# Expert outputs added to their rows in memory by the scatter, with the output product copied by ScalarE

### What is the reference?

```python
def _L0_gnn_ref(x, w1, w2, w3, b1, b2, b3, edge_row, edge_col, edge_val):
    support = x @ w1
    trans = x @ w2 + b2
    gate = jax.nn.sigmoid(x @ w3 + b3)
    msgs = support[edge_col] * edge_val[:, None]
    agg = jax.ops.segment_sum(msgs, edge_row, num_segments=n)
    out = jax.nn.relu(agg + b1)
    return trans + gate * (out - trans)

def _L0_ffn_ref(x, Wg, W, V, W2):
    gate_logits = jnp.einsum('bsd,de->bse', x, Wg)
    topv, topi = jax.lax.top_k(gate_logits, K)          # K = 2
    w = jax.nn.softmax(topv, axis=-1)
    gw = jnp.sum(w[..., None] * jax.nn.one_hot(topi, E, dtype=x.dtype), axis=-2)
    y = jnp.zeros_like(x)
    for e in range(n_experts):
        h = jax.nn.silu(jnp.einsum('bsd,df->bsf', x, W[e])) * jnp.einsum('bsd,df->bsf', x, V[e])
        y = y + gw[..., e:e + 1] * jnp.einsum('bsf,fd->bsd', h, W2[e])
    return y

x = x + _L0_gnn_ref(_layernorm(x), w1, w2, w3, b1, b2, b3, src, dst, edge_weight)
x = x + _L0_ffn_ref(_layernorm(x)[None], Wg, W, V, W2)[0]
```

### What was edited?

The mixed rows go straight to the output's rows instead of to a tensor of their own, and the pages are gathered from there. The output scatter adds to what lies in memory. What it adds is the output product alone, which ScalarE copies from the bank; VectorE's addition is gone. In ScalarE's list the copy of a page stands behind the rounding copy two pages later, and the rounding copy of hT stands ahead of the sigmoid where it stood behind it. A page buffer is free to be loaded again once its rows are transposed, where before it was free after the addition.

```diff
-    x1_rows = nc.dram_tensor("x1_rows", (ROWS, D), F32, kind="Internal").ap()
...
-                sp.dma_start(x1_rows[u * P:(u + 1) * P, :], x1[b % X1_RING][:, :]).then_inc(x1_st[b % X1_RING], 16)
+                sp.dma_start(out[u * P:(u + 1) * P, :], x1[b % X1_RING][:, :]).then_inc(x1_st[b % X1_RING], 16)
...
             def load_page(s):
                 if s < PAGES:
-                    after(pool, out_rdy, s - PAGE_RING + 1)
+                    after(pool, pageT_ps, s - PAGE_RING + 1)
                     pool.indirect_dma_start(
-                        out=page_x[s % PAGE_RING][:, :], out_offset=None, in_=x1_rows,
+                        out=page_x[s % PAGE_RING][:, :], out_offset=None, in_=out,
...
                 pool.indirect_dma_start(
                     out=out, out_offset=bass.IndirectOffsetOnAxis(ap=row_of[:, s:s + 1], axis=0),
                     in_=page_out[s % 3][:, :], in_offset=None, bounds_check=ROWS - 1, oob_is_err=False,
+                    compute_op=ALU.add,
                 ).then_inc(out_st[s % 3], 16)
...
+            def experts_copy(s):
+                after(act_e, out_st[s % 3], 16 * (s // 3))
+                act_e.wait_ge(y_ps, s + 1)
+                nc.scalar.activation(page_out[s % 3][:, :], p_y[s % 2][:, :], ACT.Copy).then_inc(out_rdy, 1)
+
...
             for s in range(PAGES):
                 page_high(s + 2)
+                if s > 1:
+                    experts_copy(s - 2)
                 hidden_low(s + 1)
+                hT_high(s)
                 sigmoid(s + 1)
-                hT_high(s)
+            experts_copy(PAGES - 2)
+            experts_copy(PAGES - 1)
...
-            def residual(s):
-                after(dve, out_st[s % 3], 16 * (s // 3))
-                dve.wait_ge(y_ps, s + 1)
-                nc.vector.tensor_tensor(page_out[s % 3][:, :], p_y[s % 2][:, :], page_x[s % PAGE_RING][:, :],
-                                        ALU.add).then_inc(out_rdy, 1)
-
...
                 hidden_sum(s + 1)
                 hT_low(s)
                 hidden(s + 1)
-                if s > 0:
-                    residual(s - 1)
-            residual(PAGES - 1)
```

### What did one profiled run look like?

How to read it: one execution, slowest core, us unless ns; L and a number is a source line. 1 busy time by engine, 2 the same in 40 slices (tenths; PEclk the granted TensorE clock), 3 DMA queues, 4 the chain that set the end, 5 groups by cost and what they waited for, 6 DMA issues and landing times. The chain is left out here.

```text
span 1310.5 us, 23588 instructions
## 1 busy us (share of the span) xinstructions
PE 1148.1 (88%) x6486; PEld 974.3 (74%) x6486; DVE 968.3 (74%) x2293; ACT 550.6 (42%) x1421; POOL 828.0 (63%) x1013
## 2 busy tenths in 40 slices
PE   5887799999979899799998999819999999999997
PEld 3676678777767777687787877718888888888885
DVE  5573788888838987977877877616777777777776
ACT  2332333333325655555555655403334333343342
POOL 3752776777655787777788788853555555455553
PEclk9888899999999999899998988859999999999998
DMA  9999667676667756755666565112333333333200
GB/s 312 347 375 335 142 155 178 148 175 158 144 140 252 224 183 193 205 163 193 190 177 216 183 203 184 67 40 88 114 119 121 118 120 121 117 119 117 76 20 2
DMA packets 106812, 213.97 MB, mean 163 GB/s; under 512 B 19394, under 2 KB 24514, under 8 KB 106688
## 3 DMA queue, kind: packets, MB, share of 16 engines
q1 hardware_dynamic: 77792, 149.66, 35.5%
q0 software_dynamic: 28896, 62.79, 18.6%
HBM read 126.65 MB, written 99.91 MB: 173 GB/s over the span
## 5 line engine op out<-in xcount | busy, mean ns | idle before, releaser
L1343 PE MATMUL bank<-w_hi,xT_hi 128*128 128x512 f32 x632 | 268.9, 425 | 17.6 <-DVE gate_in L994 11.9
L1343 PE MATMUL bank<-w_lo,xT_hi 128*128 128x512 f32 x632 | 258.1, 408 | 0.0
L1343 PE MATMUL bank<-w_hi,xT_lo 128*128 128x512 f32 x632 | 257.9, 408 | 0.0
L744 POOL DMA_INDIRECT out_rows<-page_out,row_of x106 | 107.5, 1014 | 182.1 <-DVE page_out L1321 163.7
L1496 PE MATMUL bank<-wV_parts,pageT_hi 128*128 x848 | 212.7, 341 | 1.9 <-DVE pageT_lo L939 1.8
L1498 PE MATMUL bank<-wV_parts,pageT_lo 128*128 x848 | 189.5, 223 | 0.0
L1498 PEld LDWEIGHTS bank<-wV_parts,pageT_lo 128*128 128x128 f32 x848 | 164.2, 194 | 0.0
L1496 PEld LDWEIGHTS bank<-wV_parts,pageT_hi 128*128 128x128 f32 x848 | 161.5, 190 | 2.7 <-issue 2.7
L1343 PEld LDWEIGHTS bank<-w_hi,xT_hi 128*128 128x128 f32 x632 | 125.9, 199 | 46.8 <-DVE gate_in L994 13.5
L1343 PEld LDWEIGHTS bank<-w_hi,xT_lo 128*128 128x128 f32 x632 | 125.6, 199 | 29.0
L1343 PEld LDWEIGHTS bank<-w_lo,xT_hi 128*128 128x128 f32 x632 | 126.1, 200 | 24.4 <-issue 0.5
(11 more groups left out here) (182 smaller groups left out, 2811.9 us busy)
## 6 DMA issues: line engine op xcount, KB each, us to landing
agg<-b_all SPq DMA_DIRECT2D x20, 1024.0 KB, 6.3
xT_in<-in_xT SPq DMA_DIRECT2D x79, 256.0 KB, 3.2
x_in<-in_x SPq DMA_DIRECT2D x79, 256.0 KB, 3.0
agg_in<-agg SPq DMA_DIRECT2D x79, 256.0 KB, 4.4
x_rows<-x SPq DMA_DIRECT2D x79, 256.0 KB, 6.2
lead_rows<-base_gate SPq DMA_DIRECT2D x29, 512.0 KB, 4.0
lead_in<-lead_rows SPq DMA_DIRECT2D x29, 512.0 KB, 5.9
slots<-page_meta SPq DMA_DIRECT2D x1, 4480.0 KB, 25.4
```

Of the source, the lines that this page charges most:

```text
L744: pool.indirect_dma_start(out=out, out_offset=bass.IndirectOffsetOnAxis(ap=row_of[:, s:s + 1], axis=0), in_=page_out[s % 3][:, :], in_offs ...
L1343: last = nc.tensor.matmul(ps, a[:, c, :], b[:, c, :], start=n == 0, stop=n == len(terms) - 1)
```

### What were the times without the change?

| what | value |
|---|---|
| median of 3 runs | 1314.19 us (1313.08 to 1316.95) |
| profiled execution, its own time | 1312.21 us |
| its span in the trace | 1310.5 us |
| TensorE (PE) busy, of the span | 1148.1 us (88%) |
| VectorE (DVE) | 968.3 us (74%) |
| GpSimd (POOL) | 828.0 us (63%) |
| ScalarE (ACT) | 550.6 us (42%) |
| granted TensorE clock, span | 0.943 |
| 1000 to 1100 us: PE, DVE, ACT, POOL busy | 93.28, 77.27, 39.04, 51.52 us |
| the same stretch: granted clock, DMA share | 1.00, 0.36 |

### What was predicted before the run?

VectorE's list was taken to set 3.92 us a page before the change, TensorE 3.67 us after it. The sum was 1314.2 - 26.5 + 3.4 = 1291 us; it predicted 1290 us, between 1282 and 1309.

### Faster or slower?

Change in run time: -4.2%.

The kernel takes 1260.18 us (median of 4 runs, 1257.74 to 1262.11) against 1314.54 us for the kernel before: a ratio of 0.958, with a 95% interval of 0.956 to 0.961. The profiled execution took 1262.11 us, its span is 1260.4 us.

What follows compares the result with a forecast made beforehand.

Steps and rivals of the forecast that it cites:

- VectorE sets the page before the change: Expert stage, 106 pages: VectorE's in-order list sets 3.92 us a page, idling only 0.74 us for ScalarE's hT copy.
- The change takes VectorE off the path, and TensorE sets the page: Expert stage: without the 0.69 us addition VectorE's loop falls to at most 3.23 us, below TensorE's 3.67 us.
- GpSimd stayed under TensorE's time: Expert stage: GpSimd, with two issues a page and an adding scatter's issue of 1.64 us, stays under 3.67 us.
- TensorE needs 3.67 us, so only 0.25 us a page comes back: Expert stage: TensorE's only slack worth naming is its 0.25 us wait for h, so 106 pages save 26.5 us.
- Adding scatter and its end: Issue 1.64 us against 1.01, landing 5.6 us against 2.8; one last scatter exposed at the end, 3.4 us more.
- The feared block on three output buffers: Slower case (0.08): scatters landing at 10.9 us allow a page every 4.3 us, ScalarE blocks, kernel near 1351 us.
- Early reuse of page buffers changes nothing: Page loads: freeing page buffers earlier has no effect, as loads run eight pages ahead.

### Why the kernel became 54 us faster, and where the prediction went wrong

The main cause: in the expert stage VectorE's in-order list set 3.93 us a page. The change shortened that list, and TensorE's own list of 3.41 us took over: 106 x (3.93 - 3.41) = 55 us, with 1.2 us given back at the end.

**VectorE sets the page before the change: right.** Its operations and its 0.74 us wait for ScalarE's hT copy filled the whole page. With the choice of experts, and so TensorE's register loads of their numbers, left out of the kernel before, the time stayed at 1311.0 us against 1311.7 us.

**The change takes VectorE off the path, and TensorE sets the page: right.** In the trace after, TensorE is busy 100 of 100 us. With one of its four output products a page left out of the changed kernel, it took 1241.3 us and 3.26 us a page. What stops it there is GpSimd: two issues of 1.05 and 1.60 us with 0.3 us before each make 3.26 us, so GpSimd stayed under TensorE's time, as forecast, by 0.15 us only.

**TensorE needs 3.67 us, so only 0.25 us a page comes back: wrong, and the step that failed.** It needs 3.41 us, and 0.52 us came back; 106 x 0.26 = 28 us of the miss lie in this term (1291 us summed, 1260 us measured). The prediction took TensorE's wait for h, the hidden values that VectorE makes, in the trace before as all its slack, 0.25 us a page as the matmuls' list of waits has it. That wait is counted from the modelled end of the last matmul. The weight loads of the same stretch tell more of it; waits from 1000 to 1100 us of the kernel before, in total, times, longest:

```profile
PEld bank L1506 <- DVE h L1307: 9.9, 26, 0.5
...
PE bank L1506 <- DVE h L1307: 6.4, 24, 0.4
```

By the weight loads the wait is 0.38 us a page, not 0.25 us. The Trainium skill, in "Perfetto Trace Analysis", section "Identifying the Most-Contended Engine", warns that TensorE's matmul busy share is not a good measure of how close a kernel is to the most TensorE can do, as pipelined instructions look smaller in the trace, and points to the share of peak throughput and the busy share of the weight loads instead. The trace agrees as to the weight loads: matmuls were busy 93.28 of 100 us before the change, weight loads 82.74 us, and the page fell by 13%.

The other part of the slack, 0.14 us, stood in no list of waits. Of it 0.09 us lies between h's transposes and the output products: from the first weight load of the one to that of the other it is 0.26 us before the change, 0.17 us after it, and 0.17 us in the kernel before with the choice of experts left out. The last 0.05 us has no account. What stretches this piece is a step of TensorE's sequencer: it loads two experts' numbers into registers for every page, in order, ahead of h's transposes. Undisturbed, such a load takes 0.30 us, but in the trace before 73 of the 158 that start from 905 to 1215 us took longer, most of them 0.55 to 0.60 us (900 to 1240 us; shortest, median, longest in ns):

```profile
L1485 PEldq TENSOR_LOAD <-pair_i x174: 298/304/599, 900.3 to 1238.9; - x174
```

The Trainium skill, in "DMA: Bandwidth & Descriptors", section "Latency and other measured facts", gives a floor of about 600 ns for a `tensor_load`. For these loads, which the trace names TENSOR_LOAD, the measurement decides: 0.30 us undisturbed. The long ones of this trace start 0.2 to 0.8 us after GpSimd has finished the issue of a scatter. As long as VectorE set the page, this cost nothing. Once it does not, the lengthened loads hold TensorE: with the hT copy ahead of the sigmoid alone, the addition still on VectorE, the kernel took 1273.0 us, 3.58 us a page; with the whole change except that the sigmoid stays ahead of the hT copy, 1292.2 us and 3.76 us, its loads up to 1.0 us. From this last kernel, leaving out the loads gave 1258.8 us, leaving out the scatter 1257.2 us with every load at 0.31 us or less, and replacing the gathers by direct loads 1308.3 us, with loads up to 1.07 us. So the scatter lengthens the loads, and the gather does not.

Without these loads, taking the addition off VectorE would have been enough: in that last kernel the sigmoid still stands ahead of the hT copy, VectorE still waits 0.7 us a page for it, and with the loads left out the page is TensorE's 3.41 us.

After the full change no load is lengthened: of 182 loads the longest is 0.34 us, and none starts 0.4 to 1.2 us after an issue. So of the 54 us, 38 us come already from the order of two instructions on ScalarE, without VectorE's addition leaving. The last 16 us are about the 0.17 us a page (3.58 to 3.41 us) that the loads cost in that kernel; this share is read from its trace, and the loads were taken away only from the kernel with the sigmoid ahead. The rest of the full change moves the loads and the scatters against each other; which of its parts does so was not separated. After it, 109 of the 182 loads start while a scatter is being issued, where they stay short. Neither the change nor the prediction aimed at this, so it is luck, and why they settle there was not tested: with the scatter storing instead of adding, whose issue takes 1.01 us instead of 1.60 us, only 4 of 173 loads start there, the loads met scatters again, and the kernel took 1272.3 us.

**Adding scatter and its end: mechanism right, size too large.** The issue takes 1.60 us against 1.01 us, the median landing 4.9 us against 2.8 us. But from the last write of an output buffer to the end it is 5.5 us after the change and 4.3 us before: 1.2 us more, where the prediction put 3.4 us. The last scatter took 4.1 us from the start of its issue to the end against 3.5 us, and nearly all of that is the longer issue: the landing, which the prediction had 2.8 us longer, hardly grew for this last one. The other 0.6 us is its wait behind the issue of the scatter before it. The feared block on three output buffers did not come, as the slowest landing took 6.4 us and not 10.9 us.

**Early reuse of page buffers changes nothing:** this was not tried by itself. After the change TensorE has no wait for a page's rows from 1000 to 1100 us.

### What carries over to other kernels?

When one engine's in-order list sets the pace, ask first which of its waits another engine's order of instructions causes: swapping two instructions on ScalarE, the hT copy ahead of the sigmoid, gave 38 of the 54 us. What the next engine needs is not what it took while it was waiting: its weight loads showed 0.38 us of TensorE's 0.52 us here, its matmuls 0.25 us. Look at its sequencer too, since slow steps that hide behind a wait come up once the wait is gone. Register loads in a loop are such steps: look at their longest as well as their median, and see whether they start shortly after scatters. Issuing them earlier is the obvious remedy, but was not tried here.

### What was not expected of the hardware?

A register load on TensorE's sequencer takes 0.30 us, and up to 0.60 us when it starts shortly after GpSimd has issued a plain scatter of 128 rows of 2 KB, up to 1.07 us after an adding one. The runs show that the scatter does it, not what in it: its issue and its data were only taken away together. The Trainium skill, in "Perfetto Trace Analysis", section "DMA Instruction — SWDGE (GPSIMD)", says that the profiled end of such an instruction is the end of the descriptors' making and not of the data's moving; the traces agree, as an adding scatter's issue takes 1.60 us and its landing comes a median 4.9 us after the issue. Most long loads start after the issue has ended, while the data is still on its way.

An adding scatter is dear on the DMA engines: in 100 us of the expert stage the software queue's packets rose from 4095 (26 pages) to 6522 (30 pages), from 158 to 217 a page, and its share of the 16 engines from 35.7% to 77.8%, for 11.92 and 13.50 MB. It is the adding that does this: with the scatter of the changed kernel storing instead, the queue has 158 packets a page and 39.5% in the same stretch.
